# A graph network on one core: four gather buffers in the first edge stage, loads a step ahead in the second normalisation, and sort keys split 256 x 196

## The chip, the cores and the metric

One NeuronCore of a Trainium2 chip runs the whole kernel. The metric is the time of one execution on the device in microseconds. TensorE (PE) multiplies matrices, VectorE (DVE) and ScalarE (ACT) work element by element, GpSimd (POOL) here issues indirect DMAs (gathers and scatters of rows by an index), and the queue of SyncE (SP) issues the plain DMAs. All DMAs share the core's 16 DMA engines.

## The reference

`x` is 50,000 nodes by 128 features; `src` and `dst` are the ends of 25,000 edges. Four layers follow one another, each on the normalised, rectified rows, and each adds to `x`:

```
h = relu(layernorm(x));  x = x + attention_layer(h)      # 8 heads, mean over edges of src, two batch norms, MLP of 512
h = relu(layernorm(x));  x = x + L1(h)
h = relu(layernorm(x));  x = x + hyperbolic_layer(h)
h = relu(layernorm(x));  x = x + filter_layer(h, edge_attr_50, edge_weight)

def L1(h):
    m = relu(concat(h[src], h[dst]) @ W_edge + b_edge)
    neigh = segment_sum(m, dst)
    return relu(((1 + eps) * h + neigh) @ W1 + b1) @ W2 + b2
```

## The kernel before

The nodes are handled in 98 chunks of 512 rows (`CH` = 4 x 128, `J` = 4 rows a partition), the 25,000 edges in 196 tiles of 128, or 49 groups of 512. The kernel is a row of stages; a stage has its own buffers, ends with a barrier of all engines, and is a program for each engine. In a stage, `each_phases` writes a software pipeline: every engine loops over the chunks, and a phase `(lag, f)` does `f` for the chunk that lies `lag` steps back. The order of the phases is the order of the instructions on that engine. Buffers are rings of `R` = 4 (or 2), guarded by semaphores: `after(engine, sem, value)` and `wait_ge` hold the engine, and with it all that is queued behind.

The stages that the change touches:

- Counting keys (`KeyCounts`): once for the sources alone (stage `sort_in_src`), once for the destinations inside `sum_neighbours` (stage `sum`, beside GpSimd's gathers). A key (a node number up to 50,000) is split in `high` = key div 392 and `low` = key mod 392. For each tile VectorE makes two one-hot matrices, 128 x 128 for `high` and 128 x 392 for `low` (`one_hots`, lines 340 and 341), and TensorE adds their product into a table of counts in PSUM, 128 x 392 (line 319). `dve_starts` scans the counts into the places where each key starts.
- Placing (`KeyPlaces`): for the sources in the stage `place_in_src`, for the destinations inside `node_moments` (stage `moments`, which beside it loads, transposes and measures the attention's rows). Tiles go in pairs. VectorE makes the one-hots (`dve_hot`), TensorE transposes the high one (line 431) and adds the tile to the table (434), ScalarE copies the table (447) and the transposed one-hot (449) to SBUF, TensorE multiplies these two (the look-up, line 441), and VectorE multiplies the result with the low one-hot and sums it (415); with the rank inside the tile (412) this gives the place (420), and GpSimd scatters the tile's records there (1419). TensorE's phases are: update of tile 0 of pair c, look-up of tile 1 of pair c-1, update of tile 1, look-up of tile 0; in `moments` two halves of the transposes of `y` lie between.
- Second normalisation (`second_norm`, stage `norm` again, from 2780 to 3118 us): per chunk SyncE loads `uin` and `xin` (1487, 722), ScalarE scales and shifts `uin` into `z` (1503), TensorE adds `xin` and the transposed `z` in PSUM (1523, 1526), VectorE takes mean and variance (`measure`) and then scale and bias (`coefs`, 693, 695), ScalarE the root (686) and the normalised rows (701), and SyncE stores 512 KB to `normed_stream` (1494). SyncE's order in a step c is: load c, store c-4.
- First edge stage (`edge_messages`, stage `edge`, 3120 to 3740 us): two half steps for each group of 512 edges. GpSimd gathers eight tiles for a group, `from_rows` (512 bytes a row) and `rows` (1024 bytes), into 2 buffers each (1412); TensorE waits for them (`got`) and transposes them (1758, 1760); SyncE stores `rows` to `own_rows` (1616). Beside it the same engines take every chunk of nodes through the two matmuls of `L1` and the next normalisation, with loads (1606, 1610) and two stores (1621, 1628). `each_pair` builds these loops with four bodies each.

GpSimd's loop of the edge stage is written out by hand: before group c it waits for `e_turned` of c-2 and for the store (`kept`) of c-2.

Of the kernel before, what the change touches and what calls it, by code (L numbers as in the profile page):

```python
# [19 lines left out]
LO = 392  # L20
# [21 lines left out]
class Shapes:  # L42


    def __init__(self, n_nodes, n_edges):
        self.N, self.E = n_nodes, n_edges
        self.chunks = -(-n_nodes // CH)
        self.chunks += self.chunks % 2
        self.NP = self.chunks * CH
        self.tail = n_nodes - (self.chunks - 1) * CH  # L50
        assert 0 < self.tail < CH and self.tail % J == 0
        self.tp = self.tail // J
        self.tiles = -(-n_edges // P)
# [4 lines left out]
        assert self.EP > n_edges and n_nodes + 1 <= P * LO  # L58

# [142 lines left out]
class SortState:  # L202


    def __init__(self, stack, nc, s, name):
        def sb(x, shape, dt=F32):
            return stack.enter_context(nc.sbuf_tensor(f"{name}_{x}", shape, dt))
        self.key, self.high, self.low = (sb(x, [P, 2 * P]) for x in ("key", "high", "low"))
        self.recs = sb("recs", [P, 2 * P, REC])
        self.iota = sb("iota", [P, LO], F16)  # L210
        self.starts = sb("starts", [P, LO])


class KeyCounts:


    def __init__(self, nc, st, k, s, hold, key, other, weight, rec):
        self.nc, self.k, self.s, self.hold = nc, k, s, hold
        self.key, self.other, self.weight, self.rec = key, other, weight, rec
        full = s.E // P  # L220
        self.full, self.rem = full, s.E - full * P
        self.halves = [(0, min(full, P)), (P, max(full - P, 0))]
        self.raw, self.asf = st.sb("raw", [P, 2, 2, P], I32), st.sb("asf", [P, 5, 2, P])
        self.iota_i, self.ids = st.sb("iota_i", [P, LO], I32), st.sb("ids", [P, 2 * P], I32)
        self.pads = s.EP // P - s.tiles
        self.pad = st.sb("pad", [P, self.pads * REC]) if self.pads else None
        self.hot_hi, self.hot_lo = st.sb("hot_hi", [P, R, P], BF16), st.sb("hot_lo", [P, R, LO], BF16)
        self.zeros = st.sb("zeros", [P, LO], BF16)
        self.scan, self.onesf, self.less = (st.sb(x, [P, LO]) for x in ("scan", "onesf", "less"))
        self.rowtot = st.sb("rowtot", [P, 1])  # L230
        self.psT = [st.ps(f"psT{i}", [P, 2 * P]) for i in range(2)]
        self.count = st.ps("count", [P, LO])
# [32 lines left out]
    def pool_clear(self, pool):  # L265
# [6 lines left out]
        pool.iota(self.iota_i[:], [[1, LO]], base=0, channel_multiplier=0).then_inc(self.iotas, 1)  # L272
# [44 lines left out]
    def pe_count(self, pe, t, u):  # L317
        pe.wait_ge(self.hot, t + 1)
        self.nc.tensor.matmul(self.count[:], self.hot_hi[:, u, :], self.hot_lo[:, u, :], start=False, stop=False,
                              skip_group_check=True).then_inc(self.counted, 1)  # L320

    def dve_starts(self, dve):
        nc = self.nc
        dve.wait_ge(self.counted, self.s.tiles)
        nc.vector.tensor_tensor_scan(self.scan[:], self.onesf[:], self.count[:], 0.0, ALU.mult, ALU.add).then_inc(self.chain, 1)
        dve.wait_ge(self.chain, 8)
        nc.vector.tensor_copy(self.rowtot[:], self.scan[:, LO - 1:LO]).then_inc(self.totals, 1)
        nc.vector.tensor_tensor(self.less[:], self.scan[:], self.count[:], ALU.subtract).then_inc(self.chain, 1)
        dve.wait_ge(self.offsets, 1)
        dve.wait_ge(self.chain, 9)  # L330
        nc.vector.tensor_scalar(self.hold.starts[:], self.less[:], self.psT[0][:, 0:1], None, ALU.add).then_inc(self.started, 1)

    def pe_starts(self, pe):
        pe.wait_ge(self.totals, 1)
        self.nc.tensor.matmul(self.psT[0][:, 0:1], self.k.strict[:], self.rowtot[:], start=True, stop=True).then_inc(self.offsets, 1)


def one_hots(nc, hold, high, low, t):

    nc.vector.tensor_scalar(high, hold.iota[:, 0:P], hold.high[:, bass.ds(t, 1)], None, ALU.is_equal)  # L340
    return nc.vector.tensor_scalar(low, hold.iota[:], hold.low[:, bass.ds(t, 1)], None, ALU.is_equal)


class KeyPlaces:


    def __init__(self, nc, st, k, s, hold, key, rec):
        self.nc, self.k, self.s, self.hold, self.key, self.rec = nc, k, s, hold, key, rec
        self.hot_hi, self.hot_lo = st.sb("hot_hi", [P, R, P], BF16), st.sb("hot_lo", [P, R, LO], BF16)
        self.table, self.hotT = st.sb("table", [P, R, LO]), st.sb("hotT", [P, R, P])  # L350
# [4 lines left out]
        self.count = st.ps("count", [P, LO])  # L355
        self.look = [st.ps(f"look{i}", [P, LO]) for i in range(2)]
        self.psH = [st.ps(f"psH{i}", [P, P], BF16) for i in range(2)]
# [69 lines left out]
    def pe_update(self, pe, c, u, q):  # L427
        nc, t, w = self.nc, c * 2 + q, u % 2 * 2 + q
        pe.wait_ge(self.hot, t + 1)
        after(pe, self.hotT_sb, t - 1)  # L430
        nc.tensor.transpose(self.psH[q][:], self.hot_hi[:, w, :], self.k.ident16[:]).then_inc(self.hotT_ps, 1)

        pe.wait_ge(self.copied, t + 1)
        nc.tensor.matmul(self.count[:], self.hot_hi[:, w, :], self.hot_lo[:, w, :], start=False, stop=False,
                         skip_group_check=True).then_inc(self.updated, 1)

    def pe_look(self, pe, c, u, q):
# [3 lines left out]
        self.nc.tensor.matmul(self.look[q][:], self.hotT[:, w, :], self.table[:, w, :], start=True, stop=True).then_inc(self.looked, 1)  # L441
# [1028 lines left out]
def second_norm(nc, k, s, x, U, XH, shift_rows, scale2, offset2):  # L1470

    with Stage(nc, "norm1") as st:
# [8 lines left out]
        with st.run() as block:  # L1481

            @block.sync
            def _(sp):
# [10 lines left out]
                each_phases(sp, n, [load, None, None, None, store], R)  # L1495
# [3 lines left out]
            def _(act):  # L1499
# [12 lines left out]
                each_phases(act, n, [(0, scaled), (3, normed), (2, root)], R)  # L1512

            @block.tensor
            def _(pe):
# [13 lines left out]
                each_phases(pe, n, [(1, turn)], R)  # L1529

            @block.vector
            def _(dve):
# [9 lines left out]
                each_phases(dve, n, [(2, measure), (3, coefs)], R)  # L1542
# [15 lines left out]

def edge_messages(nc, k, s, plan, L1, XH, H, out, own, edges, carry, still_rows):
# [4 lines left out]

    with Stage(nc, "edge1") as st:
        norm = Norm(nc, st, k)
        from_rows, got_rows = st.sb("from_rows", [P, 2, J, D]), st.sb("rows", [P, 2, J, 2 * D])
# [9 lines left out]
        got, kept = ([st.sem(f"{v}{i}") for i in range(2)] for v in ("got", "kept"))  # L1577
# [10 lines left out]
        with st.run() as block:  # L1588
# [5 lines left out]
            def _(sp):  # L1594
# [17 lines left out]
                def keep(h, u):  # L1612
                    if u % 2 == 0:
                        v = u // 2
                        sp.wait_ge(got[v], (h - u) * 32 + 128)
# [13 lines left out]
                each_pair(sp, [(0, load, n), (2, load2, n), (3, keep, steps), (6, store, n), (7, store2, n)])  # L1629
# [5 lines left out]
            def _(pool):  # L1635
# [14 lines left out]
            def _(act):  # L1650
# [10 lines left out]
                def take_src(h, u):  # L1661
                    if u % 2 == 0:
                        act.wait_ge(e_turned, h + 2)
                        after(act, M_ps, h - 2)
                        nc.scalar.copy(turned[:, u // 2, 0, :], psS[:]).then_inc(S_sb, 2)
# [6 lines left out]
                def relu_message(h, u):  # L1672
                    if u % 2 == 0:
                        act.wait_ge(M_ps, h + 2)
                        after(act, R_ps, h - 2)
                        nc.scalar.activation(m[:, u // 2, :], psM[:], ACT.Relu, bias=b[:]).then_inc(M_sb, 2)

                def apply(c, u):
# [3 lines left out]
                each_pair(act, [(3, root, n), (0, take, n), (0, take_src, steps), (1, relu, n), (1, relu_message, steps),  # L1682
                                (3, apply, n)])

            @block.vector
            def _(dve):
# [11 lines left out]
                def take_dst(h, u):  # L1698
                    if u % 2 == 0:
                        dve.wait_ge(e_turned, h + 2)  # L1700
                        after(dve, M_ps, h - 2)
                        nc.vector.tensor_copy(turned[:, u // 2, 1, :], psD[:]).then_inc(D_sb, 2)
# [26 lines left out]
                each_pair(dve, [(3, coefs, n), (0, take_dst, steps), (2, finish, n), (4, add, steps), (4, last, n)])  # L1729
# [5 lines left out]
            def _(pe):  # L1735
# [15 lines left out]
                def turn_edges(h, u):  # L1751
                    if u % 2 == 0:
                        v = u // 2
                        pe.wait_ge(got[v], (h - u) * 32 + 128)
# [8 lines left out]
                def mix(h, u):  # L1763
                    if u % 2 == 0:
# [3 lines left out]
                        nc.tensor.matmul(psM[:], ws[:], turned[:, u // 2, 0, :], start=True, stop=False)  # L1768
                        nc.tensor.matmul(psM[:], wd[:], turned[:, u // 2, 1, :], start=False, stop=True).then_inc(M_ps, 2)
# [9 lines left out]
                def back(h, u):  # L1779
                    if u % 2 == 0:  # L1780
                        pe.wait_ge(M_sb, h + 2)
                        after(pe, chain, h * 2)
                        for q in range(J):
                            last = nc.tensor.transpose(psR[:, q * D:(q + 1) * D], m[:, u // 2, q * P:(q + 1) * P], k.ident[:])
                        last.then_inc(R_ps, 2)
                each_pair(pe, [(1, up, n), (0, turn, n), (0, turn_edges, steps), (1, mix, steps), (2, down, n), (3, back, steps)])
# [1212 lines left out]
```

## Time and profile before

| | us |
|---|---|
| median of 3 runs | 5590.42 (5584.15 to 5598.61) |
| profiled execution | 5585.61 |
| its span | 5583.9 |
| counting the sources' keys, stretch | 258 to 365 |
| placing them (`place_in_src`) | 365 to 645 |
| neighbour sums, counting the destinations | 667 to 935 |
| `moments` with placing | 1728 to 2068 |
| second normalisation | 2780 to 3118 |
| first edge stage | 3120 to 3740 |

The rest of the span (attention, MLP, the later layers) is not touched. The page gives busy times over the whole span: TensorE 3607 us, VectorE 3911, ScalarE 2967, GpSimd 2892. Such a mean over stages with different limits tells little; the table's stages are read one by one. A busy time is the union of an engine's instructions; these overlap, so the start-to-start distance, not the duration, is what an instruction costs in a full row.

### The profile page before, as it was taken

How to read it: one execution, taken by the hardware profiler on the slowest of the kernel's cores; microseconds unless marked ns; L12 is line 12 of the kernel's file. 1: busy time of each engine (PE TensorE's matmuls, PEld its weight loads, DVE VectorE, ACT ScalarE, POOL GpSimd, SP SyncE). 2: the span in 40 equal slices, each digit the busy share in tenths (PEclk: the TensorE clock that was granted, in tenths of full speed). 3: DMA queues.
4: the chain of work that ended last, by engine and by line, in shares of the span. 5: the costliest groups of instructions: out<-in, count | busy, mean ns of one | idle time of the engine just before them, and what ended most of it. 6: DMA issues, size and time to landing. Idle time of an engine off the chain costs nothing. (4 is left out here: it accounts for less than half of the span.)

```text
span 5583.9 us, 89887 instructions
## 1 busy us (share of the span) xinstructions
PE 3607.1 (65%) x16972; PEld 2264.6 (41%) x16972; DVE 3910.5 (70%) x15140; ACT 2967.4 (53%) x8824; POOL 2891.5 (52%) x2795
## 2 busy tenths in 40 slices
PE   6687533999997869999966577766300005347674
PEld 5523201999995434444444455444200001114342
DVE  7799765999997981222266577778578877848763
ACT  8825301555554545455477555555366655559752
POOL 0027676666664553222100467647777745367467
PEclk9999855999999999999999899988755555569987
DMA  8802111000004863333389888876322224232122
GB/s 283 274 21 49 40 50 40 31 30 31 30 31 122 198 158 91 90 92 92 94 304 312 264 272 281 285 229 190 124 77 75 75 70 137 91 117 68 46 83 67
DMA packets 511240, 700.18 MB, mean 125 GB/s; under 512 B 127093, under 2 KB 286325, under 8 KB 511065
## 3 DMA queue, kind: packets, MB, share of 16 engines
q1 hardware_dynamic: 420120, 552.71, 31.8%
q0 software_dynamic: 90944, 145.77, 9.3%
q14 instruction: 143, 1.16, 0.1%
q8 instruction: 33, 0.54, 0.0%
HBM read 385.67 MB, written 326.86 MB: 128 GB/s over the span
## 5 line engine op out<-in xcount | busy, mean ns | idle before, releaser
L1412 POOL DMA_INDIRECT edge_from_rows<-normed_stream,edge_twice x196 | 207.9, 1061 | 487.6 <-DVE edge_twice L1687 377.3
L1381 ACT ACTIVATE mlp_g<-mlp_psG,mlp_b 128x512 f32<-128x512 f32 x392 | 269.3, 687 | 332.0 <-PE mlp_psG L1357 331.6
L1396 DVE SCALAR_TENSOR_TENSOR mlp_u<-mlp_psU,mlp_b,mlp_t 128x512 f32<-128x512 f32 x98 | 73.5, 750 | 531.1 <-PE mlp_psU L1363 531.1
L1412 POOL DMA_INDIRECT mlp_attr_rows<-in_edge_attr,dst_edge x196 | 195.2, 996 | 458.0 <-DMA attr_sorted<-mlp_attr_rows 418.9
L1028 POOL DMA_INDIRECT attend_hs<-normed,attend_gidx x196 | 279.2, 1425 | 215.2 <-ACT attend_gidx L1110 182.1
L1176 PE MATMUL attend_psM<-ident,attend_prod 128*128 128x128 f32 x3136 | 382.3, 275 | 0.8 <-DVE attend_prod L1098 0.8
L1176 PEld LDWEIGHTS attend_psM<-ident,attend_prod 128*128 128x128 f32 x3136 | 375.1, 192 | 3.6 <-DVE attend_prod L1098 1.4
L2511 PE MATMUL fold_psF<-dst_through,ones 128*128 128x1 f32 x2 | 0.6, 347 | 571.0 <-PEq L140 571.0
L1357 PE MATMUL mlp_psG<-mlp_t,mlp_w 128*128 128x512 f32 x784 | 354.1, 594 | 12.8 <-ACT mlp_t L1375 12.8
L1363 PE MATMUL mlp_psU<-mlp_g,mlp_w 128*128 128x512 f32 x784 | 352.3, 592 | 0.0
L1419 POOL DMA_INDIRECT out<-fold_y,dst_last x196 | 194.1, 991 | 224.6 <-ACT fold_y L2479 174.4
L1419 POOL DMA_INDIRECT rec_dst<-dst_sort_recs,moments_place x196 | 193.3, 986 | 143.7 <-DVE moments_place L420 104.9
L1419 POOL DMA_INDIRECT normed<-update_h,dst_last x196 | 204.3, 1042 | 112.8 <-ACT update_h L701 60.1
L1036 POOL DMA_INDIRECT attended<-attend_y,attend_sidx x196 | 213.8, 1091 | 76.1 <-issue 57.0
L1055 DVE TENSOR_TENSOR attend_prod<-attend_qvk 128x1024 f32<-128x1024 f32 x196 | 237.9, 1214 | 9.9 <-ACT attend_qvk L1125 9.9
L1419 POOL DMA_INDIRECT out<-update_y,dst_last x196 | 197.2, 1006 | 84.0 <-issue 58.8
L1098 DVE TENSOR_TENSOR attend_prod<-attend_prob,attend_qvk 128x1024 f32<-128x1024 f32 x196 | 238.5, 1217 | 2.4 <-PE attend_psM L1176 2.2
L1412 POOL DMA_INDIRECT edge_rows<-normed_stream,dst_key x196 | 204.5, 1043 | 66.0 <-issue 65.1
L1419 POOL DMA_INDIRECT rec_src<-src_sort_recs,place_in_src_place x196 | 193.4, 987 | 84.4 <-issue 75.5
L1060 DVE TENSOR_REDUCE attend_score<-attend_prod 128x64 f32<-128x1024 f32 x196 | 234.5, 1197 | 0.1
L1412 POOL DMA_INDIRECT edge_rows<-out,dst_other x196 | 203.6, 1039 | 59.6 <-issue 57.2
L1412 POOL DMA_INDIRECT mobius_rows<-normed,dst_other x196 | 196.1, 1000 | 70.3 <-issue 59.4
(586 smaller groups left out, 12518.0 us busy)
## 6 DMA issues: line engine op xcount, KB each, us to landing
normed_stream<-norm_xh SPq DMA_DIRECT2D x98, 512.0 KB, 3.0
edge_xh<-normed_stream SPq DMA_DIRECT2D x196, 256.0 KB
norm_xin<-in_x SPq DMA_DIRECT2D x194, 256.0 KB, 3.4
normed<-norm_h SPq DMA_DIRECT2D x98, 256.0 KB, 3.2
attended<-norm_y SPq DMA_DIRECT2D x98, 256.0 KB, 3.3
moments_y<-attended SPq DMA_DIRECT2D x98, 256.0 KB
mlp_out<-moments_turned SPq DMA_DIRECT2D x98, 256.0 KB
mlp_y<-mlp_out SPq DMA_DIRECT2D x98, 256.0 KB
```

Source lines behind the costliest of these rows:

```text
L1028: pool.indirect_dma_start(out=hs[:, u, :], out_offset=None, in_=H, in_offset=bass.IndirectOffsetOnAxis(ap=gidx[:, u:u + 1], axis=0), bound ...
L1036: pool.indirect_dma_start(out=Y, out_offset=bass.IndirectOffsetOnAxis(ap=sidx[:, u:u + 1], axis=0), in_=y[:, u, :], in_offset=None, bounds ...
L1055: nc.vector.tensor_tensor(prod[:, u % 2].rearrange("p (h g d) -> p h g d", h=HEADS, g=HEADS), q4, k4, ALU.mult).then_inc(prod_done, 1)
L1060: nc.vector.tensor_reduce(score[:, u % (2 * G), :], prod[:, u % 2].rearrange("p (a d) -> p a d", d=DH), AX.X, ALU.add).then_inc(score_done, 1)
L1098: nc.vector.tensor_tensor(prod2[:, u % 2].rearrange("p g (h d) -> p g h d", h=HEADS), p4, v4, ALU.mult).then_inc(mix_done, 1)
L1176: last = nc.tensor.matmul(psM[v][:], prod2[:, v, g, :], k.ident[:], start=g == 0, stop=g == HEADS - 1)
L1357: nc.tensor.matmul(psG[m][:], w1[:, m * P:(m + 1) * P], t[:, u, :], start=True, stop=True).then_inc(G_ps, 1)
L1363: last = nc.tensor.matmul(psU[u % 2][:], w2[:, m, :], g[:, u % 2, m, :], start=m == 0, stop=m == M - 1)
L1381: nc.scalar.activation(g[:, u % 2, m, :], psG[m][:], ACT.Gelu, bias=b1[:, m:m + 1]).then_inc(G_sb, 1)
L1396: nc.vector.scalar_tensor_tensor(u_sb[:, u, :], psU[u % 2][:], b2[:], t[:, u, :], ALU.add, ALU.add).then_inc(U_sb, 1)
L1412: pool.indirect_dma_start(out=dst, out_offset=None, in_=table, in_offset=bass.IndirectOffsetOnAxis(ap=idx, axis=0), bounds_check=bound, oo ...
L1419: pool.indirect_dma_start(out=table, out_offset=bass.IndirectOffsetOnAxis(ap=idx, axis=0), in_=src, in_offset=None, bounds_check=bound, oo ...
```

## The change

1. In `edge_messages` the buffers `from_rows` and `rows` and the semaphores `got` and `kept` become `E` = 4 deep, and GpSimd waits for groups c-4. All loops of the stage get eight bodies (`2 * E`), with `in_ring` for what still has four buffers; lags and orders stay.
2. In `second_norm` SyncE's store moves from lag 4 to 5, all phases of ScalarE and TensorE and `measure` of VectorE move one lag back, and `coefs` is put ahead of `measure`.
3. Keys are split in `high` = key div 196 (up to 256 values, `HI`) and `low` = key mod 196. The high one-hot is 256 wide, the low one 196, the table 128 x (2 x 196). Each product with the high one-hot becomes two matmuls with 128 of its columns: count, transpose and look-up (which adds both in PSUM). The starts need two scans and one more matmul for the first half's total.

```diff
-LO = 392
+LO = 196
+HALVES = 2
+HI = P * HALVES
...
     def dve_starts(self, dve):
...
+        for b in range(HALVES):
+            last = nc.vector.tensor_tensor_scan(self.scan[:, b, :], self.onesf[:, b, :], count[:, b, :], 0.0, ALU.mult, ALU.add)
+        last.then_inc(self.chain, 1)
...
+def add_counts(nc, count, high, low):
+
+    for b in range(HALVES):
+        last = nc.tensor.matmul(count[:, b * LO:(b + 1) * LO], high[:, b * P:(b + 1) * P], low, start=False, stop=False,
+                                skip_group_check=True)
+    return last
...
-    nc.vector.tensor_scalar(high, hold.iota[:, 0:P], hold.high[:, bass.ds(t, 1)], None, ALU.is_equal)
-    return nc.vector.tensor_scalar(low, hold.iota[:], hold.low[:, bass.ds(t, 1)], None, ALU.is_equal)
+    nc.vector.tensor_scalar(high, hold.iota[:], hold.high[:, bass.ds(t, 1)], None, ALU.is_equal)
+    return nc.vector.tensor_scalar(low, hold.iota[:, 0:LO], hold.low[:, bass.ds(t, 1)], None, ALU.is_equal)
...
-        self.table, self.hotT = st.sb("table", [P, R, LO]), st.sb("hotT", [P, R, P])
+        self.table, self.hotT = st.sb("table", [P, R, HALVES * LO]), st.sb("hotT", [P, R, HI])
...
-        nc.tensor.transpose(self.psH[q][:], self.hot_hi[:, w, :], self.k.ident16[:]).then_inc(self.hotT_ps, 1)
+        for b in range(HALVES):
+            last = nc.tensor.transpose(self.psH[q][:, b * P:(b + 1) * P], self.hot_hi[:, w, b * P:(b + 1) * P], self.k.ident16[:])
+        last.then_inc(self.hotT_ps, 1)
...
-        nc.tensor.matmul(self.count[:], self.hot_hi[:, w, :], self.hot_lo[:, w, :], start=False, stop=False,
-                         skip_group_check=True).then_inc(self.updated, 1)
+        add_counts(nc, self.count, self.hot_hi[:, w, :], self.hot_lo[:, w, :]).then_inc(self.updated, 1)
...
-        self.nc.tensor.matmul(self.look[q][:], self.hotT[:, w, :], self.table[:, w, :], start=True, stop=True).then_inc(self.looked, 1)
+        for b in range(HALVES):
+            last = self.nc.tensor.matmul(self.look[q][:], self.hotT[:, w, b * P:(b + 1) * P], self.table[:, w, b * LO:(b + 1) * LO],
+                                         start=b == 0, stop=b == HALVES - 1)
+        last.then_inc(self.looked, 1)
...
-                each_phases(sp, n, [load, None, None, None, store], R)
+                each_phases(sp, n, [load, None, None, None, None, store], R)
...
-                each_phases(act, n, [(0, scaled), (3, normed), (2, root)], R)
+                each_phases(act, n, [(1, scaled), (4, normed), (3, root)], R)
...
-                each_phases(pe, n, [(1, turn)], R)
+                each_phases(pe, n, [(2, turn)], R)
...
-                each_phases(dve, n, [(2, measure), (3, coefs)], R)
+                each_phases(dve, n, [(4, coefs), (3, measure)], R)
...
+    E = 4
...
-        from_rows, got_rows = st.sb("from_rows", [P, 2, J, D]), st.sb("rows", [P, 2, J, 2 * D])
+        from_rows, got_rows = st.sb("from_rows", [P, E, J, D]), st.sb("rows", [P, E, J, 2 * D])
...
-        got, kept = ([st.sem(f"{v}{i}") for i in range(2)] for v in ("got", "kept"))
+        got, kept = ([st.sem(f"{v}{i}") for i in range(E)] for v in ("got", "kept"))
...
-                    v = c % 2
-                    after(pool, e_turned, 2 * (c - 1))
-                    after(pool, kept[v], 16 * (c // 2))
+                    v = c % E
+                    after(pool, e_turned, 2 * (c - E + 1))
+                    after(pool, kept[v], 16 * (c // E))
...
-                each_pair(pe, [(1, up, n), (0, turn, n), (0, turn_edges, steps), (1, mix, steps), (2, down, n), (3, back, steps)])
+                each_pair(pe, [(1, in_ring(up), n), (0, in_ring(turn), n), (0, turn_edges, steps), (1, mix, steps), (2, in_ring(down), n), (3, back, steps)], 2 * E)
```

## Rows read from the trace of the kernel before

**Rows 1.** One tile's view: duration min/median/max ns, first and last start us.

```profile
L415 DVE SCALAR_TENSOR_TENSOR place_in_src_junk<-place_in_src_look,place_in_src_hot_lo x196: 553/560/568, 370.3 to 638.5; 128x392 f32<-128x392 f32 x196
...
L415 DVE SCALAR_TENSOR_TENSOR moments_junk<-moments_look,moments_hot_lo x196: 552/559/564, 1739.6 to 2063.4; 128x392 f32<-128x392 f32 x196
...
L1503 ACT ACTIVATE norm_z<-norm_uin,bn_offset,bn_scale x98: 799/812/816, 2783.2 to 3107.4; 128x512 f32<-128x512 f32 x98
...
L1665 ACT COPY edge_turned<-edge_psS x49: 585/585/589, 3137.6 to 3714.9; 128x512 f32<-128x512 f32 x49
```

**Rows 2.** Busy time by stretch: length, PE, PEld, DVE, ACT, POOL, clock, DMA share, GB/s.

```profile
667.00:935.00 268.00, 90.98 (x211) 23.02 (x211) 164.06 (x606) 0.00 (x0) 201.12 (x202) 0.50 0.17 49
...
140.00:180.00 40.00, 29.91 (x216) 24.46 (x214) 34.94 (x185) 38.67 (x101) 0.00 (x0) 1.00 1.00 330
...
3160.00:3700.00 540.00, 394.99 (x1945) 277.52 (x1943) 387.54 (x1366) 311.31 (x706) 374.62 (x356) 0.91 0.88 280
2840.00:3100.00 260.00, 159.24 (x780) 107.04 (x780) 169.55 (x856) 185.66 (x468) 0.00 (x0) 0.99 0.91 314
1760.00:2060.00 300.00, 244.24 (x1073) 124.19 (x1072) 282.02 (x1252) 168.15 (x448) 176.54 (x179) 1.00 0.81 196
```

**Rows 3.** Order of time in the edge stage: start us, us, instruction, idle before.

```profile
3302.78 1.11 PE L1758 MATMUL edge_psS<-ident,edge_from_rows 128*128 128x128 f32 x4 [3.59 <-DMA edge_rows<-normed_stream,dst_key]
3312.89 0.60 PE L1758 MATMUL edge_psS<-ident,edge_from_rows 128*128 128x128 f32 x4
...
3326.17 0.99 POOL L1412 DMA_INDIRECT edge_from_rows<-normed_stream,edge_twice  x1 [4.79 <-issue]
3327.47 1.00 POOL L1412 DMA_INDIRECT edge_rows<-normed_stream,dst_key  x1 [0.30 <-issue]
```

**Rows 4.** Waits of ScalarE, and of SyncE's queue in the second normalisation: total, times, longest.

```profile
ACT norm_z L1503 <- DMA norm_uin<-mlp_out: 97.7, 96, 4.5
...
SPq L1493 <- ACT norm_xh L701: 148.3, 98, 6.5
```

**Rows 5.** Order of time in moments, one pair of tiles, VectorE and TensorE.

```profile
1900.87 0.25 DVE L340 TENSOR_SCALAR moments_hot_hi<-dst_sort_iota,dst_sort_high 128x128 bf16<-128x128 f16 x1
1901.04 0.31 DVE L341 TENSOR_SCALAR moments_hot_lo<-dst_sort_iota,dst_sort_low 128x392 bf16<-128x392 f16 x1
...
1901.27 0.25 DVE L340 TENSOR_SCALAR moments_hot_hi<-dst_sort_iota,dst_sort_high 128x128 bf16<-128x128 f16 x1
...
1901.72 0.82 PE L441 MATMUL moments_look<-moments_table,moments_hotT 128*128 128x392 f32 x2
...
1903.29 0.56 DVE L415 SCALAR_TENSOR_TENSOR moments_junk<-moments_look,moments_hot_lo 128x392 f32<-128x392 f32 x1
```

**Rows 6.** Groups by line, 450 to 550 us (place_in_src): busy us, mean ns, idle before.

```profile
L1419 POOL DMA_INDIRECT rec_src<-src_sort_recs,place_in_src_place x72 | 71.0, 985 | 29.9 <-issue 29.6 <-DVE place_in_src_place L420 0.3
...
L415 DVE SCALAR_TENSOR_TENSOR place_in_src_junk<-place_in_src_look,place_in_src_hot_lo 128x392 f32<-128x392 f32 x72 | 40.3, 560 | 0.0
L447 ACT COPY place_in_src_table<-place_in_src_count 128x392 f32<-128x392 f32 x72 | 34.9, 485 | 3.5 <-PE place_in_src_count L434 2.0
L412 DVE SCALAR_TENSOR_TENSOR place_in_src_junk<-place_in_src_keys,src_sort_key,lower 128x128 f32<-128x128 int32 x73 | 25.3, 347 | 0.0
...
L449 ACT CAST place_in_src_hotT<-place_in_src_psH 128x128 f32<-128x128 bf16 x73 | 19.4, 265 | 44.4 <-PE place_in_src_psH L431 44.4
```

**Rows 7.** Groups by line: copies out of PSUM, at 280 to 340 and 3250 to 3350 us.

```profile
L298 DVE COPY src_sort_key<-sort_in_src_psT 128x256 f32<-128x256 f32 x1 | 0.4, 424 | 0.5 <-PE sort_in_src_psT L309 0.5
...
L1702 DVE COPY edge_turned<-edge_psD 128x512 f32<-128x512 f32 x8 | 5.5, 691 | 13.3 <-PE edge_psD L1760 13.2
```

**Rows 8.** Order of time: eight matmuls of the edge stage, each with its weight load.

```profile
3309.24 1.05 PE L1775 MATMUL edge_psB<-edge_w,edge_a 128*128 128x128 f32 x8
```

**Rows 9.** Order of time in place_in_src: a pair's second look-up and its taker.

```profile
502.69 0.82 PE L441 MATMUL place_in_src_look<-place_in_src_table,place_in_src_hotT 128*128 128x392 f32 x2
...
503.67 0.56 DVE L415 SCALAR_TENSOR_TENSOR place_in_src_junk<-place_in_src_look,place_in_src_hot_lo 128x392 f32<-128x392 f32 x1
```

More of the change, by code:

```diff
@@ L57, in __init__ @@
         self.EP = self.T * P
-        assert self.EP > n_edges and n_nodes + 1 <= P * LO
+        assert self.EP > n_edges and n_nodes + 1 <= HI * LO
 def after(eng, sem, value):
@@ L318, in pe_count @@
         pe.wait_ge(self.hot, t + 1)
-        self.nc.tensor.matmul(self.count[:], self.hot_hi[:, u, :], self.hot_lo[:, u, :], start=False, stop=False,
-                              skip_group_check=True).then_inc(self.counted, 1)
+        add_counts(self.nc, self.count, self.hot_hi[:, u, :], self.hot_lo[:, u, :]).then_inc(self.counted, 1)
     def dve_starts(self, dve):
@@ L324, in dve_starts @@
         dve.wait_ge(self.counted, self.s.tiles)
-        nc.vector.tensor_tensor_scan(self.scan[:], self.onesf[:], self.count[:], 0.0, ALU.mult, ALU.add).then_inc(self.chain, 1)
+        count = self.count[:].rearrange("p (b l) -> p b l", b=HALVES)
+        for b in range(HALVES):
+            last = nc.vector.tensor_tensor_scan(self.scan[:, b, :], self.onesf[:, b, :], count[:, b, :], 0.0, ALU.mult, ALU.add)
+        last.then_inc(self.chain, 1)
         dve.wait_ge(self.chain, 8)
-        nc.vector.tensor_copy(self.rowtot[:], self.scan[:, LO - 1:LO]).then_inc(self.totals, 1)
@@ L328, in dve_starts @@
-        nc.vector.tensor_tensor(self.less[:], self.scan[:], self.count[:], ALU.subtract).then_inc(self.chain, 1)
+        nc.vector.tensor_copy(self.rowtot[:], self.scan[:, :, LO - 1]).then_inc(self.totals, 1)
+        nc.vector.tensor_tensor(self.less[:], self.scan[:], count, ALU.subtract).then_inc(self.chain, 1)
         dve.wait_ge(self.offsets, 1)
         dve.wait_ge(self.chain, 9)
-        nc.vector.tensor_scalar(self.hold.starts[:], self.less[:], self.psT[0][:, 0:1], None, ALU.add).then_inc(self.started, 1)
+        for b in range(HALVES):
+            last = nc.vector.tensor_scalar(self.hold.starts[:, b * LO:(b + 1) * LO], self.less[:, b, :], self.psT[0][:, b:b + 1], None, ALU.add)
@@ L333, in pe_starts @@
+        last.then_inc(self.started, 1)
     def pe_starts(self, pe):
         pe.wait_ge(self.totals, 1)
-        self.nc.tensor.matmul(self.psT[0][:, 0:1], self.k.strict[:], self.rowtot[:], start=True, stop=True).then_inc(self.offsets, 1)
+        self.nc.tensor.matmul(self.psT[0][:, 0:HALVES], self.k.strict[:], self.rowtot[:], start=True, stop=False, skip_group_check=True)
+        self.nc.tensor.matmul(self.psT[0][:, 1:HALVES], self.k.ones[:], self.rowtot[:, 0:1], start=False, stop=True,
+                              skip_group_check=True).then_inc(self.offsets, 1)
@@ L354, in __init__ @@
         self.place = st.sb("place", [P, s.tiles], U32)
-        self.count = st.ps("count", [P, LO])
+        self.count = st.ps("count", [P, HALVES * LO])
         self.look = [st.ps(f"look{i}", [P, LO]) for i in range(2)]
-        self.psH = [st.ps(f"psH{i}", [P, P], BF16) for i in range(2)]
+        self.psH = [st.ps(f"psH{i}", [P, HI], BF16) for i in range(2)]
         (self.blank, self.hot, self.updated, self.hotT_ps, self.copied, self.hotT_sb, self.ranked, self.looked, self.placed,
@@ L1628, in store2 @@
                         sp.dma_start(rows(out, c), o[:, u]).then_inc(os[u], 16)
-                each_pair(sp, [(0, load, n), (2, load2, n), (3, keep, steps), (6, store, n), (7, store2, n)])
+                each_pair(sp, [(0, in_ring(load), n), (2, in_ring(load2), n), (3, keep, steps), (6, in_ring(store), n), (7, in_ring(store2), n)], 2 * E)
                 all_landed(sp, kept, s.echunks)
@@ L1664, in take_src @@
                         after(act, M_ps, h - 2)
-                        nc.scalar.copy(turned[:, u // 2, 0, :], psS[:]).then_inc(S_sb, 2)
+                        nc.scalar.copy(turned[:, u // 2 % 2, 0, :], psS[:]).then_inc(S_sb, 2)
                 def relu(c, u):
@@ L1728, in last @@
                     nc.vector.tensor_tensor(o[:, u], o[:, u], h2[:, u], ALU.add).then_inc(o_done, 1)
-                each_pair(dve, [(3, coefs, n), (0, take_dst, steps), (2, finish, n), (4, add, steps), (4, last, n)])
+                each_pair(dve, [(3, in_ring(coefs), n), (0, take_dst, steps), (2, in_ring(finish), n), (4, add, steps), (4, in_ring(last), n)], 2 * E)
                 dve.wait_ge(carried, 1)
```

41 lines of the change are left out of this document (22 added, 19 removed).

## The prediction

> **What bounds the kernel now.** The stages run one after another with a barrier between them, so a change is worth what it takes off its own stage; the page's chain of waits covers only the end of the run and says nothing of the stages changed here. I therefore read the busy time by stretch first, to find each stage's scarce resource, then the first and last start of one instruction per step, which give the step's length, then the waits and the order of time inside one step.
>
> First edge stage: one step (a group of 512 edges beside two chunks of nodes) takes (3714.9 - 3137.6) / 48 = 12.03 us [rows 1]. The DMA engines are busy 0.88 of it, GpSimd 374.6 of 540 us, VectorE 387.5 [rows 2]: nobody is full. TensorE stands 3.59 us waiting for gathered rows, and the pair after it, which doesn't wait, follows in 3312.89 - 3302.78 = 10.1 us [rows 3]. GpSimd in turn stands 4.79 us between two gathers [rows 3]: with two buffers it may not gather group c before group c-2 is transposed and stored. It is a ring too short, and the two wait for each other in turn.
>
> Second normalisation: a step is (3107.4 - 2783.2) / 97 = 3.34 us [rows 1]; ScalarE stands 97.7 us until `norm_uin` lands, and the queue of SyncE stands 148.3 us before a store, with the next loads behind it [rows 4]. The DMA engines are busy 0.91 here, at 314 GB/s; in the first normalisation they reach 1.00 at 330 GB/s [rows 2], so there is a little room.
>
> Placing the keys: a tile takes (638.5 - 370.3) / 195 = 1.375 us in the stage of the sources, (2063.4 - 1739.6) / 195 = 1.660 us in the one of the destinations, called moments [rows 1]; in the latter VectorE is busy 282.0 of 300 us and GpSimd only 176.5 [rows 2].
>
> **The change part by part.** All sums are made against the profiled execution, 5583.9 us of span and 1.7 us around it, 5585.6 us; the median of the runs is 5590.4, 4.8 us above it, and I add that at the end.
>
> *Edge stage, four buffers.* No instruction is added. GpSimd may be three groups ahead, so its waits on `e_turned` and `kept` go. What is late next? GpSimd itself: eight gathers at 374.62 / 356 = 1.052 us [rows 2] and 0.30 us between them [rows 3] are 10.8 us. The DMA engines: 0.88 x 12.03 = 10.6 us of full work. The other engines: a step without a wait took 10.1 us [rows 3]. So the floor is 10.8, and three resources within 7% of one another don't reach it; I take 11.2 us. 48 steps x 0.83 = -40 us. Ends: -59 us at the floor, and 0 if the DMA engines give no more than they do. The larger semaphore ring makes the loops eight bodies long instead of four: same instructions, half the jumps, cost 0. The own rows' store is issued at the same place of SyncE's queue; nothing waits for it any more within four groups.
>
> *Second normalisation, loads a step ahead.* On SyncE the store goes behind one more load, so load c+1 stands behind the store of chunk c-5 and not c-4, one step of 3.3 us earlier. What it must wait for besides, the turned chunk c-3, is older than that. ScalarE, TensorE and VectorE keep their distances to each other; VectorE now runs `coefs` before `measure`, so root, coefs, measure and the next root follow one another in a ring; it holds VectorE's work, 169.55 of 260 us [rows 2] or 2.2 us a step, and one short root of ScalarE, and stays below the step. ScalarE's own work is 185.66 us in 260 [rows 2], 2.4 us a step. The DMA engines' own work is 0.91 x 3.34 = 3.04 us a step: that is the floor, and the first normalisation shows that they can be kept at 1.00. I take 3.15 us: 97 x 0.19 = -18 us, ends 0 and -29.
>
> *Keys split 256 x 196.* VectorE per tile: the two one-hots change from 128 and 392 elements to 256 and 196. Start to start they cost 0.17 and 0.23 us [rows 5], 0.00023 us an element, so 68 fewer elements are -0.02 us. The look-up product (line 415) goes from 392 to 196 elements: it takes 0.560 against 0.347 us for 128 elements of line 412 [rows 6], 0.81 ns an element, -0.16 us; by copies out of PSUM, 424 ns for 256 and 691 for 512 elements [rows 7], 1.04 ns, -0.20. I take -0.19. ScalarE: the copy of the turned one-hot goes from 128 to 256 elements; by lines 447 and 449, 485 and 265 ns for 392 and 128 [rows 6], +0.11 us. TensorE: the columns stay but for one more transpose of 128; the matmuls of a tile become twice as many, each with its own weight load: four loads more. In the row of line 1775 eight matmuls of 128 columns, each with its load, take 1.05 us, of which about 0.3 is the last one's latency [rows 8]: 0.11 us each, load hidden. I take +0.12 us a tile, ends 0 and 0.44 (four loads unhidden at that spacing).
>
> The Trainium skill speaks against this edit: "TensorE: Matmul & The Clock Gate", section "The mechanism", says that a weight load overlaps matmuls in flight only when its row group differs, and here all use the whole array. Its section "LDWEIGHTS (loading the stationary operand)" gives P / 1.2 ns, an estimate of 0.107 us for each of the four loads. By that rule the row of line 1775 should show loads and matmuls one after the other; it doesn't, and I follow the row. What it would give is rival B.
>
> In the stage of the sources, per pair of tiles (now 2.75 us): the look-up of the second tile starts on TensorE at 502.69, ends at 503.51, and VectorE takes it at 503.67 [rows 9], so only 0.16 us are free there. TensorE comes 0.12 later and VectorE would come 0.2 earlier, so the saving ahead of that point is lost and only the second product's own 0.19 stays: 2.56 us. GpSimd scatters each tile in 0.985 us [rows 6] and 0.30 between, 2.57 us a pair. I take 2.59: 98 x 0.16 = -16 us, ends 0 and -21. In moments (3.32 us a pair) the same look-up starts at 1901.72 and takes 0.82 us, VectorE takes it at 1903.29 [rows 5]: 0.75 us free, so VectorE gets both: 3.32 - 2 x 0.21 = 2.90 us. ScalarE's two longer copies (+0.11 each) push TensorE's second half 0.2 us back, which nearly uses the rest; the DMA engines go from 0.81 [rows 2] to 0.92. I take 2.95: 98 x 0.37 = -36 us, ends -10 and -41.
>
> In the two counting stretches only the 0.02 us a tile counts. The sources' count is VectorE alone, -3 us. The destinations' count lies beside GpSimd's gathers, which take 201 of 268 us, with 0.3 between each, against VectorE's 164 [rows 2]: 0. Without that cover it would be -4. The starts need a second scan, copy and matmul, under 1 us each time: +1.
>
> Sum: -40 - 18 - 16 - 36 - 3 + 1 = -112 us. 5585.6 - 112 + 4.8 = 5478 us.
>
> **The rivals.**
>
> A, the DMA engines are the wall. Both larger gains of the load and gather side need the DMA engines above the 0.88 and 0.91 that they show. Long bursts of stores beside gathers of 512 bytes may not fill them better. For it: no stretch of the edge stage is at 1.00. Against: the first normalisation is. With half of each gone, -20 and -6 in place of -40 and -18: 5510 us. With both gone 5536.
>
> B, slower: the doubled weight loads. If a weight load is not hidden behind the matmul ahead of it, each tile gets 4 x 0.11 = 0.44 us on TensorE. TensorE is busy 244.2 of 300 us in moments [rows 2], 1.35 us of a tile's 1.66, so it becomes 1.79 us, +0.13 x 196 = +25 us. In the sources' stage the second look-up comes 0.44 later with 0.16 free, +0.28 a pair less the 0.19 of the product, +9 us. So +34 stands in place of -52, and the sources' count gets some +0.1 a tile, +20: 5590 + 54 = 5644 us with the two loading edits at nothing, 5586 with them whole. With x us a tile unhidden, 196 (x - 0.28) + 98 (x - 0.35) passes zero at x = 0.30, two or three of the four loads; from there the key split costs, and the change as a whole is slower if A holds beside it. Against it speaks the row of line 1775 [rows 8].
>
> C, the key split brings nothing because another link is as late: in the sources' stage GpSimd's scatter (2.57 us a pair) is nearly there anyway, and in moments the chain one-hot, transpose, copy, look-up. Then -5 and -15 in place of -52: 5510 us.
>
> D, everything to its floor: -59 - 29 - 21 - 41 - 4 + 1 = -153: 5437 us.
>
> **How the numbers follow.** Forecast (between 5455 and 5500) 0.50; A 0.17; B 0.05, of which 0.03 slower; C 0.15; D 0.08; A and C together, 5542, 0.05. The predicted time is the forecast's, 5478. The range leaves out the worse half of A and C together, B, and the outer part of D: 5443 to 5542. About 0.3%, 17 us, is what a measurement of this kernel can tell from no change. Faster by more than that: all of it but B and a little of the rest, 0.93; within, 0.04; slower, 0.03.
>
> **What would show it.** In the edge stage the idle time of GpSimd before `edge_from_rows` beyond 0.30 us and TensorE's wait before line 1758 should be nearly gone, the step at 11.2 us, the DMA share above 0.93; if TensorE's wait is gone and the step is not shorter, A is right. In the second normalisation ScalarE's wait for `norm_uin` should fall to some 30 us and the step to 3.15; if the wait stays with the share at 0.91, latency was not the limit. The look-up product should take about 0.37 us; the tile should be 1.30 us in the sources' stage, with GpSimd's gap at 0.30, and 1.48 in moments. If TensorE's matmuls of line 441 stand more than 0.17 us apart, B is at work. What would make it wrong: a step of SyncE's queue that is late in its turn, or a slower granted clock in the placing stages, now 1.00 [rows 2].

## The result and the profile after

The changed kernel takes 5408.5 us (median; 5403.5 to 5413.3) against 5589.3 us of the kernel before, measured beside it: ratio 0.9678, 95% interval 0.9666 to 0.9689, or -181 us. Forecast were 5478 us and a range of 5443 to 5542: the direction was right, the gain was 1.6 times the forecast one (181 us for 112), and the time lies below the range, below even rival D (5437 us), which had everything at what I took for its floor.

The profiled execution has a span of 5407.1 us, 176.8 less than before. I took one instruction or transfer of each stage as its mark and compared the distance from its first start to that of the next stage's mark in both traces. The first stretch runs from the start of the span; `+1` for the starts, in the forecast's sum, has no line of its own.

| stretch | forecast, us | change in the trace, us |
|---|---|---|
| counting the sources' keys | -3 | -3.1 |
| placing them, to the start of the sums | -16 | -14.8 |
| sums, with the destinations' count | 0 | -0.8 |
| attention, then MLP (untouched) | 0 | +1.7, +1.1 |
| moments | -36 | -37.0 |
| second normalisation | -18 | -70.6 |
| first edge stage | -40 | -50.9 |
| all later stages (untouched) | 0 | -2.4 |

So the parts of the key split were forecast to within 1.2 us each, the edge stage came out 11 us better, and the second normalisation alone holds 53 of the 70 us that were missed. The step lengths tell the same. The view of one tile's instructions of the changed kernel, which answers to [rows 1] (duration min/median/max in ns, first and last start in us):

```profile
L432 DVE SCALAR_TENSOR_TENSOR place_in_src_junk<-place_in_src_look,place_in_src_hot_lo x196: 346/360/364, 367.2 to 614.2; 128x196 f32<-128x196 f32 x196
...
L432 DVE SCALAR_TENSOR_TENSOR moments_junk<-moments_look,moments_hot_lo x196: 347/354/360, 1722.6 to 2009.2; 128x196 f32<-128x196 f32 x196
...
L1524 ACT ACTIVATE norm_z<-norm_uin,bn_offset,bn_scale x98: 797/812/832, 2730.3 to 2984.8; 128x512 f32<-128x512 f32 x98
...
L1692 ACT COPY edge_turned<-edge_psS x49: 585/585/592, 3014.1 to 3538.3; 128x512 f32<-128x512 f32 x49
```

A tile of the sources takes (614.2 - 367.2) / 195 = 1.267 us (1.375 before), one of the destinations 1.470 (1.660), a step of the second normalisation (2984.8 - 2730.3) / 97 = 2.624 us (3.342), a step of the edge stage (3538.3 - 3014.1) / 48 = 10.92 us (12.03). The busy times by stretch of the changed kernel, which answer to [rows 2] (length, PE, PEld, DVE, ACT, POOL, granted clock, DMA share, GB/s):

```profile
140.00:180.00 40.00, 30.17 (x219) 24.69 (x218) 35.15 (x185) 38.72 (x101) 0.00 (x0) 1.00 0.99 330
2790.00:2950.00 160.00, 122.80 (x615) 82.52 (x613) 130.10 (x677) 146.35 (x368) 0.00 (x0) 1.00 1.04 402
...
3040.00:3500.00 460.00, 352.67 (x1834) 243.29 (x1835) 366.22 (x1292) 295.55 (x668) 357.89 (x336) 0.96 0.96 308
1760.00:1980.00 220.00, 202.97 (x1483) 162.32 (x1484) 204.54 (x1039) 150.97 (x371) 144.51 (x149) 1.00 0.87 220
```

The second row holds the surprise: the second normalisation moves 402 GB/s, where the first normalisation, at a DMA share of 0.99, moves 330. ScalarE's wait for `norm_uin` fell to the 30 us that were foreseen (97.7 us in [rows 4]), and SyncE's queue stands 44.2 us before a store in place of 148.3:

```profile
ACT norm_z L1524 <- DMA norm_uin<-mlp_out: 29.6, 79, 4.5
...
SPq L1514 <- ACT norm_xh L722: 44.2, 70, 2.4
```

In the edge stage GpSimd's groups of gathers now have no idle time but that of issuing. By line, from 3040 to 3500 us (count | busy us, mean ns | idle before):

```profile
L1433 POOL DMA_INDIRECT edge_from_rows<-normed_stream,edge_twice x168 | 181.6, 1081 | 51.2 <-issue 50.0 <-PE edge_psD L1787 1.2
L1433 POOL DMA_INDIRECT edge_rows<-normed_stream,dst_key x168 | 177.1, 1054 | 51.2 <-issue 51.2
```

102.4 us idle in 336 gathers are 0.305 each, the 0.30 of [rows 3]; the gap of 4.79 us there has no successor. Eight times (1.067 + 0.305) is 10.98 us (10.92 by the step's length): GpSimd is full.

### The profile page after: what moved, and what is told of

It is laid out like the page before. It is cut to its first block and busy times, and to the rows that moved or that the text cites. A ratio compares the mean times of both kernels' runs of the same rounds, so it can differ in the third digit from the quotient of the medians.

```text
span 5407.1 us, 93488 instructions
## 1 busy us (share of the span) xinstructions
PE 3586.8 (66%) x18936; PEld 2415.0 (45%) x18936; DVE 3824.1 (71%) x15144; ACT 2993.3 (55%) x8824; POOL 2890.1 (53%) x2795
## 5 line engine op out<-in xcount | busy, mean ns | idle before, releaser
L1076 DVE TENSOR_TENSOR attend_prod<-attend_qvk 128x1024 f32<-128x1024 f32 x196 | 238.0, 1214 | 10.7 <-ACT attend_qvk L1146 10.6
L1378 PEld LDWEIGHTS mlp_psG<-mlp_t,mlp_w 128*128 128x128 f32 x784 | 149.9, 191 | 201.9 <-issue 199.6
```

The costliest lines, as they stand in the source:

```text
L1076: nc.vector.tensor_tensor(prod[:, u % 2].rearrange("p (h g d) -> p h g d", h=HEADS, g=HEADS), q4, k4, ALU.mult).then_inc(prod_done, 1)
L1378: nc.tensor.matmul(psG[m][:], w1[:, m * P:(m + 1) * P], t[:, u, :], start=True, stop=True).then_inc(G_ps, 1)
```

## The experiments

Time differences are to the kernel before, run beside each. e1 to e4, e8, e11 and e12 have four times each; e5, e6, e7, e9 and e10 have one, and their readings rest on the length of a step in its profile.

**Each part alone.** The edits of the diff, one at a time on the kernel before. First the second normalisation:

```diff
-                each_phases(sp, n, [load, None, None, None, store], R)
+                each_phases(sp, n, [load, None, None, None, None, store], R)
...
-                each_phases(dve, n, [(2, measure), (3, coefs)], R)
+                each_phases(dve, n, [(4, coefs), (3, measure)], R)
```

> The kernel before with the edit of the second normalisation alone. Theory W (the share of busy DMA engines is not their work; only the latency of a load held the stage, and ScalarE's 2.4 us a step is next): step about 2.6 us in place of 3.34, total -66 to -72 us. Rival of the prediction (the DMA engines' work of 3.04 us a step is a floor, the rest of the gain came from the other parts): step 3.04 or more, total at most -29 us.

Measured: 5523.7 us, ratio 0.9875 (0.9859 to 0.9891), -68 us; the step is 2.63 us:

```profile
L1503 ACT ACTIVATE norm_z<-norm_uin,bn_offset,bn_scale x98: 797/812/856, 2785.0 to 3039.7; 128x512 f32<-128x512 f32 x98
```

The supposed floor of 3.04 us is not one; the rival is out.

> The kernel before with four gather buffers in the edge stage alone. Theory: GpSimd is the floor, step 10.9 us in place of 12.03, total -50 to -56 us. Rival (the edge stage gains only because the key split or the normalisation changed what comes before it): less than -40 us.

Measured: 5534.6 us, ratio 0.9896 (0.9879 to 0.9912), -57 us, a step of 10.78 us. A little more than expected; the rival is out.

> The kernel before with the key split alone. Theory: placing the sources falls to GpSimd's pace, 1.275 us a tile (-18 us), moments to 1.47 us a tile (-37), the sources' count gives 3: total -55 to -62 us. Rival (the parts are not additive, and the key split is worth less alone): more than 10 us away from that. With additive parts the three single edits together give the whole, -177 to -181 us.

Measured: 5539.1 us, ratio 0.9905 (0.9889 to 0.9922), -52.5 us; 1.264 us a tile in the sources' stage and 1.473 in moments, both as expected, the total 2.5 us short of the expected band, which is within what the interval allows (in its profile the untouched second normalisation is 7 us longer than in the kernel before, at 3.41 us a step). Together the three give -68 - 57 - 52.5 = -177.5 against -181 for the whole: the parts are additive within the measurement.

**Which half of the normalisation's edit?** As e1, with VectorE's old order kept:

```diff
-                each_phases(dve, n, [(2, measure), (3, coefs)], R)
+                each_phases(dve, n, [(3, measure), (4, coefs)], R)
```

> As e1_norm, but VectorE keeps its old order, measure before coefs, so that only the distance of the loads changes. If the loads' distance is the cause: the same step of 2.6 to 2.7 us and the same total as e1_norm within 8 us. If the order of VectorE is what counts: step 3.0 us or more.

Measured: 5521.1 us, ratio 0.9871 (0.9855 to 0.9888), -70.5 us, step 2.635 us. The order of `coefs` and `measure` is worth nothing; the distance of the loads is all of it.

**What does a DMA share of 1.00 mean?** The prediction took the first normalisation as the sample of full DMA engines. An extra load shows whether they were full:

```diff
                     load_x(nc, sp, s, x, xin[:, u], c, xl[u])
+                    sent(sp, sl, c, u)
+                    sp.dma_start(spare[:, u], rows(x, c if not (isinstance(c, int) and c == n - 1) else 0)).then_inc(sl[u], 16)
...
```

> The changed kernel, with one more load of 256 KB a chunk in the first normalisation, into a buffer that nobody reads: 1024 KB a step in place of 768. That stage shows a DMA share of 1.00 at 330 GB/s. If the share means that the DMA engines are full: step 2.40 to 3.2 us, still 330 GB/s. If ScalarE (38.7 of 40 us) bounds it and the share only says that transfers are under way: step 2.4 to 2.65 us, 390 GB/s and more.

The same stretch of the first normalisation with the load:

```profile
140.00:180.00 40.00, 27.10 (x196) 22.28 (x196) 31.50 (x166) 36.26 (x90) 0.00 (x0) 1.00 1.05 400
```

400 GB/s in place of 330, at a share of 1.05. A third more bytes made the step 2.66 us in place of 2.40 (last start of `norm_h` at 275.6 us in place of 250.4), 11% and not 33%, a hundredth of a microsecond above the band of the second theory. Over 60 to 240 us the rate is 395 GB/s. A share of 0.99 had left room for a fifth more. The one run took 5441.2 us.

**Where the DMA engines do end.** The same load in the second normalisation of the changed kernel, where the step was 2.62 us:

> The changed kernel, with one more load of 256 KB a chunk in the second normalisation: 1280 KB a step in place of 1024 in 2.62 us (402 GB/s, share 1.04). If the DMA engines are at their end near 400 to 430 GB/s: step 3.05 to 3.25 us. If there is still room: the step stays at 2.6 to 2.75 us, near 490 GB/s.

```profile
2830.00:2980.00 150.00, 93.41 (x466) 62.67 (x466) 97.71 (x507) 110.93 (x281) 0.00 (x0) 1.00 1.04 406
```

The step grew to (3039.8 - 2730.1) / 97 = 3.19 us, 22% more time for 25% more bytes, and the rate stayed: 406 GB/s (5469.3 us in all). This is the wall. Does ScalarE, busy 146.4 of 160 us, hold the stage as well? One wide instruction in place of four:

```diff
-                    norm.act_apply(act, xh[:, u, :, 0:D], psX[u][:].rearrange("p (j d) -> p j d", j=J), c, u).then_inc(h_done, 1)
+                    act.wait_ge(norm.coefs, c + 1)
+                    nc.scalar.activation(xh[:, u, :, 0:D], psX[u][:].rearrange("p (j d) -> p j d", j=J), ACT.Relu, bias=norm.bias[:, u, 0:1],
+                                         scale=norm.scale[:, u, 0:1]).then_inc(h_done, 1)
```

> The changed kernel, where ScalarE writes the normalised rows of a chunk in one instruction of 512 elements in place of four of 128 (all with the first row's scale and bias; the scale of the other three rows is left out). ScalarE's work falls from 2.4 to 1.7 us a step or so. If ScalarE sets the step of 2.62 us: 2.3 to 2.45 us, where the DMA engines or VectorE come next. If the DMA engines are the wall at 400 GB/s: step 2.6 us.

```profile
2800.00:2950.00 150.00, 115.71 (x580) 77.98 (x579) 122.16 (x638) 96.12 (x173) 0.00 (x0) 1.00 1.04 405
```

ScalarE is busy 96 of 150 us now, but the step is (2985.8 - 2736.2) / 97 = 2.57 us, only 0.05 less, at 405 GB/s, and the time 5408.1 us. Where this stage is as in the changed kernel, its step is 2.61 to 2.66 us from one profile to another (e9, e10, e11), so the 0.05 is hardly more than that spread. ScalarE's freed time went into waiting for `norm_uin`: 54 us of these 150, where it was 13 us from 2790 to 2950 in the changed kernel. So the rate of the transfers sets the step, near 405 GB/s. Whether the DMA engines themselves or what they read and write ends it, no run here tells.

**Loads two steps ahead.**

```diff
-                each_phases(sp, n, [load, None, None, None, None, store], R)
+                each_phases(sp, n, [load, None, None, None, None, None, store], R)
...
-                each_phases(act, n, [(1, scaled), (4, normed), (3, root)], R)
+                each_phases(act, n, [(2, scaled), (5, normed), (4, root)], R)
...
```

> The changed kernel with the loads of the second normalisation one more step ahead (store at lag 6, ScalarE, TensorE and VectorE one more lag back). If latency still costs something (ScalarE waits 0.2 us a step for its load): step 2.45 us, -10 to -17 us against the changed kernel, 5395 us. If the ring of four buffers or the DMA engines hold the step: same time within 5 us, or slower.

Measured: 5403.1 us, ratio 0.9654 (0.9638 to 0.9670), step 2.566 us at 408 GB/s. The step of 2.45 us and the 10 us were not reached. A second pair of runs put it beside the changed kernel on one chip:

> The changed kernel once more, beside e12 on the same chip: ratio 0.966 to 0.969 to the kernel before.

> The kernel of e8_norm1_deep again, beside e11. If the second step of distance is worth anything: 4 to 8 us below e11 (its step was 2.566 against 2.624 us). If not: the same within 3 us.

Measured: the changed kernel 5410.7 us, ratio 0.9680 (0.9664 to 0.9696), step 2.663 us; loads two steps ahead 5402.8 us, ratio 0.9666 (0.9650 to 0.9683), step 2.561 us. The medians are 8 us apart, which was expected if the second step of distance is worth anything, and 97 x 0.10 = 10 us by the steps agrees. The intervals of the ratios overlap, but each of its four times (up to 5406.2 us) is below each of the changed kernel's (from 5409.7), so it is probably the faster version. At the wall of 405 to 408 GB/s, little more is to be had in this stage without moving fewer bytes.

**What sets the edge stage?** Six gathers a group in place of eight (the semaphore counts that are waited for go down with them):

```diff
-                        gather_rows(pool, from_rows[:, v, q, :], half_rows, twice[:, t:t + 1], half_bound, got[v])
+                        if c < E or q < 2:
+                            gather_rows(pool, from_rows[:, v, q, :], half_rows, twice[:, t:t + 1], half_bound, got[v])
...
```

> The changed kernel, where GpSimd gathers two of a group's four from_rows tiles only for the first four groups (later groups find the old rows in the other two: half of those source rows are left out). GpSimd has six gathers a group, 8.2 us, in place of eight, 10.9. If GpSimd sets the edge stage's step of 10.92 us: 10.0 to 10.3 us, the length of a step without a wait before. If the DMA engines set it: 10.5 to 10.9 us, since only 128 of 3400 KB go.

Measured: 5361.4 us (one run), a step of (3491.7 - 3016.0) / 48 = 9.91 us, a little below the band of the first theory:

```profile
3050.00:3440.00 390.00, 312.71 (x1742) 217.94 (x1741) 345.00 (x1225) 274.30 (x630) 256.53 (x247) 1.00 1.01 333
```

And the contrary: all gathers, and one more load of 256 KB a chunk.

> The changed kernel, with one more load of 256 KB a chunk in the edge stage into a buffer that nobody reads: 3.93 MB a step in place of 3.41. The share is 0.96 to 0.98 now, at 308 to 314 GB/s. If the DMA engines' wall is near 400 GB/s here too: the step stays at 10.9 to 11.2 us, 350 GB/s and more. If the share is right and the stage is at its wall: 12.2 to 12.6 us.

Measured: 5409.3 us (one run), a step of (3539.8 - 3015.4) / 48 = 10.93 us:

```profile
3050.00:3500.00 450.00, 350.28 (x1817) 240.15 (x1816) 363.13 (x1281) 292.87 (x660) 349.66 (x330) 0.95 1.06 357
```

15% more bytes, 357 GB/s in place of 309, and a step that is no longer than before. Less work for GpSimd gives a whole microsecond. So GpSimd sets the step, and the DMA engines, at a share of 0.96, had room. What sets the 9.91 us of e9, where GpSimd is busy 256.5 of 390 us, is open.

## Why the prediction was wrong, point by point

**The step that failed** is one sentence of the second normalisation: "The DMA engines' own work is 0.91 x 3.34 = 3.04 us a step: that is the floor, and the first normalisation shows that they can be kept at 1.00." It treats the DMA share, which is made up of the time that packets take, as the engines' work. Three traces show that it isn't: 1 MB took 0.91 x 3.34 = 3.04 us of share before, 1.04 x 2.62 = 2.73 after, and with 1.25 MB (e6) 1.04 x 3.19 = 3.32, or 2.66 a MB. That would fit a share that also counts time in which a packet only waits, but no run looks inside a packet's time. The stage that I took for the sample of full engines is bound by ScalarE, which is busy 38.67 of 40 us in the very row that I quoted for its DMA share; e5 put a third more bytes through it. The highest rates are 395 to 408 GB/s (e5 to e8), 2.6 us for this step's 1 MB, and that is where the step now stands. The cause was right (a load that was asked for too late, e4), its place was right (SyncE's queue behind the store), and only the size was off, -18 for -70.6.

The Trainium skill, "DMA: Bandwidth & Descriptors", section "Where 436 GB/s comes from", gives 435 GB/s for the fabric and 425 as measured for 16 MB, by which an estimate of this step is 2.4 to 2.5 us. The same section of the Trainium skill calls another limit the binding one for transfers between HBM and SBUF, some 358 GB/s, an estimate of 2.9 us, close to my floor. The trace decides against that one: this core, working alone, moved 402 GB/s and took 2.62 us.

**The edge stage.** The wait that goes, the one that comes next (GpSimd's pace) and its price were right: the floor of 10.8 us was reached, 10.78 with this part alone (e2) and 10.92 in the whole, where a gather took 1.067 us on average and not the 1.052 of the sum. The term that was mis-sized is again the DMA engines': I read 10.6 us of work off the share and added 0.4 us because three resources seemed to be within 7% of each other. e10 shows that the DMA engines weren't one of them. The foreseen sign was wrong too: TensorE's wait for gathered rows is not nearly gone. It is 73.4 us in 460 where it was 102.2 in 540, since a stage that GpSimd paces must wait for GpSimd somewhere (with two gathers fewer, in e9, this wait is no longer among TensorE's longer ones):

```profile
PE edge_psS L1785 <- DMA edge_rows<-normed_stream,dst_key: 73.4, 35, 4.8
...
POOL edge_from_rows L1433 <- issue: 50.0, 164, 0.3
```

It was the second row, GpSimd's longest gap (0.3 us now), that had to be watched.

**Placing the keys** went as worked out. One pair's second look-up in the sources' stage (499.81) and its taker (500.71), in order of time, answer to [rows 9]; the next look-up follows with its weight loads:

```profile
499.81 0.85 PE L460 MATMUL place_in_src_look<-place_in_src_table,place_in_src_hotT 128*128 128x196 f32 x4
...
500.66 0.34 PE L350 MATMUL place_in_src_count<-place_in_src_hot_lo,place_in_src_hot_hi 128*128 128x196 bf16 x2
500.71 0.36 DVE L432 SCALAR_TENSOR_TENSOR place_in_src_junk<-place_in_src_look,place_in_src_hot_lo 128x196 f32<-128x196 f32 x1
500.76 0.63 PEld L460 LDWEIGHTS place_in_src_look<-place_in_src_table,place_in_src_hotT 128*128 128x128 f32 x4
...
500.84 0.85 PE L460 MATMUL place_in_src_look<-place_in_src_table,place_in_src_hotT 128*128 128x196 f32 x4
```

Four look-up matmuls with four weight loads take 0.85 us where two took 0.82, and the product on VectorE 0.36 us for the 0.37 expected. VectorE takes the look-up that ended at 500.66 at once, at 500.71: of the slack of 0.16 us 0.05 is left, nearly as forecast, and the pair is at 2.53 us by VectorE, where the chain gave 2.56 and 2.59 was taken. GpSimd is later still: VectorE's last place starts at 614.61 us, and eight scatters follow it, with 0.30 or 0.31 between them:

```profile
614.61 0.16 DVE L437 TENSOR_TENSOR place_in_src_place<-place_in_src_rank,place_in_src_base 128x2 uint32<-128x2 f32 x1
615.34 0.97 POOL L1440 DMA_INDIRECT rec_src<-src_sort_recs,place_in_src_place  x1 [0.30 <-issue]
...
624.28 0.97 POOL L1440 DMA_INDIRECT rec_src<-src_sort_recs,place_in_src_place  x1 [0.30 <-issue]
```

The last scatter of the kernel before, whose last place started at 639.07 us:

```profile
642.24 0.97 POOL L1419 DMA_INDIRECT rec_src<-src_sort_recs,place_in_src_place  x1 [0.30 <-issue]
```

The tail has grown from 3.2 to 9.7 us, which is why 21 us off VectorE's stretch are 14.8 off the stage. GpSimd's scatters come every (624.3 - 370.6) / 195 = 1.301 us: they set this stage's length now. In moments, where GpSimd has time, both savings of VectorE count: 1.470 us a tile for the 1.475 taken.

**The rivals.** A (the DMA engines are the wall) named the right resource for the normalisation at the wrong height, and is refuted for the edge stage (e10). B (weight loads unhidden): refuted. A tile has four loads more, two of them in the look-up, which takes 0.03 us more and not 0.22; in moments TensorE is busy 202.97 / 220 x 1.470 = 1.36 us a tile, where it was 1.35 and B has 1.79. The rule of the Trainium skill that the prediction quotes (an overlap only when the row group differs) doesn't hold for these full-array matmuls, as the row of line 1775 had said: four loads of some 0.19 us each lie within the 0.85 us of their matmuls, which stand (0.85 - 0.33) / 3 = 0.17 us apart, at the bound that was named and not beyond it. C had the right link in the sources' stage, GpSimd's scatter, which comes last there now, but it costs 6.5 us of VectorE's 21 and not nearly all; in moments nothing of C shows. D is the instructive one: "everything to its floor" was 5437 us and the kernel took 5408, because one of its floors was the misread share: the second normalisation gave 70.6 us for D's 29, while the edge stage (50.9 for 59), the sources' stage (14.8 for 21) and moments (37.0 for 41) all stayed short of theirs. A bound that rests on one reading is no safer than the reading, so the range's low end of 5443 was not one either.

The two counting stretches (-3.1 and -0.8) were as forecast: VectorE's 0.02 us a tile where it is alone, nothing beside the gathers. The loops of eight bodies cost nothing visible.

## What to carry to other kernels

The share of busy DMA engines is not a utilisation: before calling it a wall, look whether some engine is full in the same stretch, and compare the GB/s with the highest of any stretch or of a run with one more load. Where an engine waits for a load whose issue stands behind a store in SyncE's queue, count the steps between issue and use against the time to landing; one step more was worth 21% of this stage. A deeper ring helps up to the pace of the engine that fills it: for the indirect DMAs of these stages that is GpSimd's 1.3 to 1.4 us each, even where the DMA engines have room left.

## What the runs showed of the hardware

- The share of busy DMA engines goes above one (1.04 to 1.06), and within one stage the same bytes count for less of it at a higher rate. Share divided by rate, in ms per GB: second normalisation 2.90 at 314 GB/s (0.91 / 314) and 2.59 at 402; first normalisation 3.00 at 330 and 2.66 at 395 (e5); edge stage 3.12 at 308 and 2.97 at 357 (e10).
- Plain loads and stores of 256 and 512 KB together reach 395 to 408 GB/s on one core and stay there when bytes are added (e6, 406) or ScalarE's work is taken away (e7, 405).
- At that rate a store of 512 KB to `normed_stream` takes 4.6 us from issue to landing (median), where it took 3.0 at 314 GB/s before.
- A gather or scatter of 128 rows holds GpSimd on average 0.98 us in the placing stages, 1.01 in the sums and 1.03 to 1.08 in the edge stage, and 0.30 more until the next one that has nothing to wait for; with a DMA share of 1.06 beside it (e10) it is 1.04 to 1.08 as well. In the attention, which this document doesn't follow, the gathers take longer, 1.43 us on average.
- Weight loads overlap full-array matmuls: four loads and four matmuls of 196 columns take 0.85 us, two loads and two matmuls of 392 columns 0.82.
